# Two reorderings in a fused attention and mixture-of-experts block: the last query/key stores ahead of a unit's loads, and VectorE's low parts two segments behind

### What does this kernel compute?

```python
x = x + attention(layernorm(x), ctx, ctx)      # 16 heads of 16; 8 heads in segments of 256 tokens,
                                               # 8 heads in segments of 512, every second token; gated
x = x + ffn(layernorm(x))                      # a base SwiGLU MLP for all tokens, and 8 experts
...
probs = softmax(xt @ gate_w)                   # each token goes to its best 2 of 8 experts
topw, topi = jax.lax.top_k(probs, 2)
topw = topw / sum(topw)
for e in range(8):
    ye = silu(xt @ gate_part) * (xt @ up_part) @ exp_wd[e]
    out = out + cw[:, e:e + 1] * ye
```

### What does the change do?

SyncE: the loads of the third attention unit (index 2) move behind the stores of the last two segments' queries and keys. VectorE: the low part of segment s is taken behind the variance of segment s + 2 and ahead of the normalisation of segment s + 1; before, it came directly behind the normalisation of s. The hardware loop over pairs of segments is gone: the steps are unrolled.

```diff
@@ SyncE
-            for u in range(1, QBUF):
-                sp.wait_ge(qk_stored[u % 2], at(qk_stored[u % 2], 32 * (u // 2 + 1)))
-                load_unit(u, (0, 2))
+            sp.wait_ge(qk_stored[1], at(qk_stored[1], 32))
+            load_unit(1, (0, 2))
             for h in range(2):
                 store_qk(NSEG // 2 - 1, h)
+            sp.wait_ge(qk_stored[0], at(qk_stored[0], 64))
+            load_unit(2, (0, 2))
             for u in range(1, UNITS + 1):
@@ VectorE
             ve.wait_ge(xbo_rdy, NSEG)
-            residual1(0, 0)
-            with ve.Fori(0, NSEG // 2 - 1) as i:
-                loop_of(i, 8)
-                for h in range(2):
-                    residual1(2 * i + (h + 1), 1 - h)
-                    norm2(2 * i + h, h, i)
-                    token_low2(2 * i + h, h)
-            loop_end(NSEG // 2 - 1)
-            residual1(NSEG - 1, 1)
-            norm2(NSEG - 2, 0, NSEG // 2 - 1)
-            norm2(NSEG - 1, 1, NSEG // 2 - 1)
-            for h in range(2):
-                token_low2(NSEG - 2 + h, h)
+            for s in range(NSEG + 2):
+                if s < NSEG:
+                    residual1(s, s % 2)
+                if s >= 2:
+                    token_low2(s - 2, s % 2)
+                if 1 <= s <= NSEG:
+                    norm2(s - 1, (s - 1) % 2, (s - 1) // 2)
```

### What does the profiler show before the change?

One profiled execution on the slowest core, in us unless ns is written; L12 is line 12 of the kernel. 1 busy time (PEld: TensorE's weight loads), 2 busy tenths in 40 slices (PEclk: granted clock), 3 DMA queues, 4 the chain that ended last, 5 costly groups with the idle time before them and its releaser, 6 DMA issues.

```text
span 681.9 us, 14480 instructions
## 1 busy us (share of the span) xinstructions
PE 603.5 (89%) x4445; PEld 535.7 (79%) x4446; DVE 379.4 (56%) x824; ACT 258.3 (38%) x519; POOL 253.5 (37%) x204
## 2 busy tenths in 40 slices
PE   2999579999998565998999999999999999999993
PEld 1888356666666443898899999999999999999992
DVE  7674558888766565579998343333333333433331
ACT  1554055453546123544333333333333333333331
POOL 5564214445443443323323304234343433334321
PEclk9999779999999868999999999999999999999997
DMA  7798935799994733475645345774645483712211
GB/s 244 264 290 278 242 90 139 195 231 268 286 296 166 232 112 128 159 227 183 229 165 182 112 154 159 284 243 102 215 108 188 135 293 87 251 31 34 43 17 23
DMA packets 68776, 120.76 MB, mean 177 GB/s; under 512 B 8224, under 2 KB 43552, under 8 KB 68736
## 3 DMA queue, kind: packets, MB, share of 16 engines
q1 hardware_dynamic: 58464, 108.42, 49.7%
q0 software_dynamic: 7488, 10.23, 8.6%
q10 hardware_dynamic: 2784, 1.59, 0.9%
HBM read 73.80 MB, written 46.40 MB: 176 GB/s over the span
## 4 chain that ended last, share of the span: by engine, by line
PE 66%; DVE 17%; SPq 5%; issue 5%; ACT 2%; DMA 2%; ACTq 1%; POOL 0%; DVEq 0%; POOLq 0%
PE bank L1067 10%; PE bank L1068 9%; PE bank L1069 9%; PE bank L1095 5%; PE bank L1098 5%; PE bank L1079 5%; PE bank L1097 4%; PE bank L971 3%; DVE nmax L1333 3%; DVE rinv L1357 3%; PE bank L904 2%; PE bank L938 2%; PE bank L962 2%; PE bank L963 2%; SPq L391 2%
## 5 line engine op out<-in xcount | busy, mean ns | idle before, releaser
L1571 DVE TENSOR_TENSOR act<-sg,bank 128x384 f32<-128x384 f32 x110 | 57.2, 520 | 172.9 <-PE bank L1069 152.2
L579 POOL TENSOR_TENSOR hl<-raw,hl 128x768 fp32r<-128x768 f32 x42 | 77.1, 1836 | 135.3 <-ACT hl L739 135.3
L662 POOL DMA_INDIRECT out<-ye,toki x39 | 61.8, 1585 | 164.5 <-ACT ye L821 125.0
L800 ACT ACTIVATE sg<-bank 128x384 f32<-128x384 f32 x110 | 51.1, 464 | 170.5 <-PE bank L1069 170.5
L1067 PE MATMUL bank<-ring,xjh 128*128 x312 | 104.1, 334 | 3.3 <-issue 3.1
L1095 PE MATMUL bank<-ring,act_h 128*128 (+1 forms) x330 | 102.2, 310 | 5.2 <-DVE y_s L1596 3.9
L1069 PE MATMUL bank<-ring,xjh 128*128 x312 | 100.7, 323 | 0.0
L1068 PE MATMUL bank<-ring,xjl 128*128 x312 | 100.6, 322 | 0.0
L1098 PE MATMUL bank<-ring,act_l 128*128 (+1 forms) x330 | 90.5, 282 | 0.0
L807 ACT ACTIVATE act_h<-bank 128x384 fp32r<-128x384 f32 x110 | 54.1, 492 | 77.3 <-PE bank L1079 77.3
L1097 PE MATMUL bank<-ring,act_h 128*128 (+1 forms) x275 | 77.3, 281 | 0.0
(11 more groups left out here) (179 smaller groups left out, 1171.0 us busy)
## 6 DMA issues: line engine op xcount, KB each, us to landing
split_tab<-hl SPq DMA_DIRECT2D x28, 704.0 KB, 4.0
ring<-split_tab SPq DMA_DIRECT2D x28, 704.0 KB
raw<-L_ffn_exp_wgu SPq DMA_DIRECT2D x32, 352.0 KB, 4.6
q_st<-qk_tab SPq DMA_DIRECT2D x48, 128.0 KB, 3.7
k_st<-qk_tab SPq DMA_DIRECT2D x96, 64.0 KB, 3.7
split_tab<-hl SPq DMA_DIRECT2D x7, 768.0 KB, 4.4
ring<-split_tab SPq DMA_DIRECT2D x7, 768.0 KB
ring<-split_tab SPq DMA_DIRECT2D x7, 640.0 KB
```

The source lines that it names most:

```text
L579: pool.tensor_tensor(hl[r][:, 1, :], raw[r][:, :], hl[r][:, 0, :].bitcast(F32), ALU.subtract).then_inc(lo_rdy, 1)
L662: pool.indirect_dma_start(out[:, :], bass.IndirectOffsetOnAxis(toki[:, t:t + 1], 0), ye[t % DEEP][:, :], None, compute_op=ALU.add).then_in ...
```

### What were the times without the change?

| | before |
|---|---|
| time, median of 3 | 686.25 us (684.91 to 687.5) |
| the profiled execution's own time, span | 683.95 us, 681.9 us |
| busy: TensorE matmul, VectorE, ScalarE, GpSimd | 89%, 56%, 38%, 37% |
| granted TensorE clock, mean | 0.969 |
| granted clock in slices 5 and 6 (68 to 102 us), tenths | 7, 7 |
| granted clock in slices 14, 15, 16 (222 to 273 us), tenths | 8, 6, 8 |
| raw expert weights (352 KB), issue to landing, median | 4.6 us |

### What was predicted before the run?

The prediction saw ScalarE waiting for stores at attention's start and VectorE setting the pace in the residuals' stage. It summed 686.25 - 5.6 - 7.8 = 672.9 us and forecast 673.0 us, within 669.5 and 678.5.

### Faster or slower?

New time over old: 0.9842, so faster.

The changed kernel takes 674.98 us (median; 674.37 to 677.38) against 686.34 us: ratio 0.9842, 95% interval 0.9812 to 0.9872, so 1.6% faster. The profiled execution took 674.83 us with a span of 672.8 us, against 681.9 us before.

The account below looks back on a forecast made before the run.

Parts of the forecast that it names:

- 5.6 us: Start of attention: issuing the last queries' and keys' stores before the third unit's loads saves 5.6 us of ScalarE's wait.
- VectorE's waits for the high parts: Residuals' stage: six segments' low parts lose their wait, nearly all of 11.7 us idle, about -10 us.
- the new period of 3.7: Residuals' stage: without the wait, low parts follow each other by VectorE's work alone, 3.72 us instead of 5.31.
- the term of 7.8 us: Residuals' stage, VectorE's new order: about -10 us of waits, +1.8 at the end, +0.4 for weight chunks; -7.8 us.
- 0.4 us: Residuals' stage: weight chunks need 3.6 us per segment, just under the period of 3.7; +0.4 us taken for them.
- The tail: End of the residuals' stage: low 6 waits 1.6 us before normalisation 7, and low 7 waits again; +1.8 us.
- both terms: Attention's start, -5.6 us, and the residuals' stage, -7.8 us; both should reach the kernel's end.
- its way to the other side: Stores and chunk loads contend, base MLP starts longer at lower clock: 687 us; within 0.5% 0.04, slower 0.01.

### Why the prediction held for the total, and which term was too large

**Main cause of the gain: the stores of the last queries and keys left earlier.** ScalarE's first exponential waits for them, and they stood behind twelve loads of a unit that is needed only a unit later. With only this part of the change the kernel took 678.67 us instead of 684.92, 6.2 us less; both parts together gave 11.4 us in a separate measurement. The prediction had 5.6 us for it, from the issue time of the loads (5.7 us). In the profile the first residual came 5.7 us earlier with both parts. That this is so close is partly luck, as two deviations go against each other. The stores landed later than their issue says: from the last store's issue to the table load of the exponentials it was 4.9 us before (86.93 - 82.01) and 6.2 us after (82.72 - 76.48); all runs together, 4.9 and 5.3 us in the two with the old order, 6.2 to 6.7 in the four with the new one. There the third unit's loads are issued right behind the stores; that it is these loads which slow them was not tested. And attention itself ran 1.0 to 1.5 us shorter (table load to first residual 143.2 us before, 142.2 with this part alone, 141.8 with both). In the 10 us from 80 us on TensorE idled 7.25 us before, 3.07 with this part alone and 0.59 with both, and from 5 to 10 us behind the table load its granted clock was 0.80 before and 0.99 or 1.00 in these two.

**VectorE's waits for the high parts vanished, as predicted.** In the stage of the residuals the low part of a segment was moved behind the next segment's work. The prediction said that ScalarE's answer (1.6 to 2.0 us behind the normalisation) would be there once the next residual and variance were done. The trace after shows no wait ahead of six of the eight low parts; 11.7 us of idle time became 3.4 us.

**The failed step: "the new period of 3.7", and with it the term of 7.8 us for this stage.** The period is the time from one segment's low part to the next one's. The prediction took the new order to leave the duration of each VectorE instruction as it was. It did not: the low parts came 4.1 to 4.7 us apart. Before, the normalisation ran while GpSimd waited or took its root of 128x2 values, and its two instructions took 0.73 us together. In the new order it follows the low part, and at that moment ScalarE has just given GpSimd the high part of a weight chunk to subtract from the raw one (1.67 us, from the on-chip memory SBUF back to SBUF). The first normalising instruction is then held until the subtraction has ended: at 232.10 it starts, GpSimd ends at 233.28, the pair ends at 233.75; at 240.65, 242.22 and 242.70. Six pairs took 1.65, 1.42, 2.05, 1.60, 1.78 and 2.17 us, 10.7 us together where 4.4 are needed. These 6.3 us lie on VectorE, which sets the pace. The stage got 3.6 us shorter instead of 7.8: six waits gone, 10.5 us; 1.8 us more at the end; 6.3 us of held normalisations; and, by difference, about 1.2 us less of VectorE's own time. The prediction had nothing for that last part: it took 3.72 us of work from one pair of segments, but before the change the segments alternated between 3.47 and 3.72 us, and unrolled, with GpSimd's work moved, they take 3.46 (mean). The weight chunks, for which the prediction added 0.4 us (their steps add up to 7.1 us for two segments, not 7.2), cost nothing that shows. So a free stage would have gained more than was said: 8.7 us with GpSimd's work moved. Run without the collision, with GpSimd's same work begun just behind the normalisation, each normalising instruction took 403 to 413 ns, the stage 32.1 us instead of 37.2, and the kernel 670.81 us, against 675.00 us for a kernel measured beside it that kept the collision and differs from the changed kernel only in the order of the last two segments. (Of these 4.2 us not all is the collision's: in the profiles the stage was 3.4 us shorter.) The rival, that the chain of the weight chunks sets the pace, falls with it: there that chain starts later and the stage is shorter.

The Trainium skill has this as a rule in "SBUF — State Buffer", section "SBUF: two separate sides": VectorE and GpSimd share a pair of ports, which is "an exclusive lock, not a bandwidth split", and whoever comes first keeps it for the whole instruction. By "VectorE: DVE Perf Modes", section "Mode 2×_2P", an fp32 tensor_scalar between SBUF operands is of the form that takes both ports. The trace agrees for GpSimd's subtraction: 256 elements in 0.41 us when free, and up to 1.73 us for one instruction when GpSimd was first. It does not for GpSimd's root, as far as the profile's times for it go: shown from 245.63 to 246.46 in the kernel before, it left the normalisation of 245.69 at 0.74 us. The trace of the kernel before had shown the hold too, in the first stage: an addition of 128x2 elements on VectorE that takes 0.17 us elsewhere took 1.00 us, to 53.56, while GpSimd subtracted until 53.53, and the normalisation itself took 3.75 us while GpSimd cleared a tile.

```profile
10.55 5.58 POOL L585 MEMSET k_st<- 128x2048 f32 x3
10.64 3.75 DVE L1260 TENSOR_SCALAR xn<-x_all,mv,rstd 128x256 f32<-128x256 f32 x2 [0.26 <-POOL rstd L548]
...
51.72 1.81 POOL L579 TENSOR_TENSOR hl<-raw,hl 128x768 fp32r<-128x768 f32 x1
...
52.56 1.00 DVE L1256 TENSOR_SCALAR veps<-mv 128x2 f32<-128x2 f32 x1
```

**The tail was priced right in the stage.** The prediction added 1.8 us for the last two low parts, each of which now waits for its own segment's high part. From the end of the normalisation of segment 6 to the end of the last low part it was 3.65 us before and 5.47 us after. With the old order of the last two segments put back the stage was 1.7 us shorter, but the kernel took 675.00 us, so none of it was seen in the time.

**What failed without showing in the sum.** The prediction let both terms run through to the end. The first did. Of the second, VectorE's new order alone gave a ratio of 0.9981 (0.9960 to 1.0003), about 1 us, although its stage was 2.8 us shorter in the profiled execution: there the base MLP began at a granted clock of 0.74, 22 matmuls in the 5 us from its first one on instead of 30, and the part behind the stage took 1.9 us more. Counted so, the clock was 1.00 in the kernel before, in the kernel after and with the stores alone, 0.74 with VectorE's order alone, 0.85 with GpSimd's work moved and 0.86 with the old order of the last two segments; the part behind the stage took 410.9 to 411.2 us in the first three and 412.8, 412.5 and 412.0 us in the others. The kernel after and the one with VectorE's order alone have the same program for this stage and differ in the clock, so the order of this stage alone does not decide it; with one profile of each kernel, what does is open. The prediction had named the lower clock at this point only in its way to the other side. It is also open whether the two halves together give more than their sum (11.4 us against 6.2 + 1.2); the intervals allow that they do not.

So the total of 673.0 us came within 2 us of 674.98 partly by luck. The VectorE term was 4.2 us too large, and the profiled spans fell by 9.1 us where the prediction's terms add up to 13.4. But the timed medians fell by 11.4 us: the profiled execution of the kernel before took 683.95 us, less than every timed one (684.91 to 687.5).

### What carries over to other kernels?

Before an instruction is moved in an engine's order, look at what the other engines do at its new place: where VectorE's SBUF-to-SBUF tensor_scalar (one tensor with scalars, as in the normalisation) met a GpSimd subtraction or clearing that had begun, it was held to that one's end (1.10 to 1.97 us here, for 0.41), and the profile shows this as a long instruction and not as idle time. A median of one group's durations against its minimum (989 against 399 ns here) finds it; moving the GpSimd instruction by one wait took it away. In a DMA queue, put first what an engine waits for, and what is needed a stage later behind it.

### What did the runs show of the hardware?

- VectorE's normalising instruction (128x256 fp32, SBUF to SBUF): 0.40 to 0.41 us free, up to 1.73 us with GpSimd's subtraction running; the held one ended 0.15 us behind GpSimd's in all six cases (233.42 and 233.28; 242.37 and 242.22). GpSimd's subtraction kept its 1.67 us.
- VectorE's residual, which has one operand in PSUM, took 0.68 us and the two statistics 0.75 us beside a running subtraction (in the run with GpSimd's work moved onto them), the same as without one. The low part, which reads PSUM too, kept its 0.69 us beside one (235.96 in the kernel after).
- VectorE's addition of 128x2 elements, SBUF to SBUF: 0.17 us free, 1.00 us behind GpSimd's subtraction in the kernel before and 1.77 us with VectorE's order alone.
- GpSimd's root of 128x2 elements, 0.83 us in the profile, did not hold the normalisation that began 0.06 us behind it (0.74 us).
- The 5 us from the base MLP's first matmul on held 30 matmuls at a granted clock of 1.00, 26 at 0.86, 25 at 0.85 and 22 at 0.74; from the end of the stage before it to the end of the span it was 410.9 to 411.2, 412.0, 412.5 and 412.8 us.
